# Expert weights split two tiles ahead on ScalarE, GpSimd's two subtractions between its scatters

**Profile.** One profiled execution on the slowest core, in us unless ns is written; L12 is line 12 of the kernel. 1 busy time (PEld: TensorE's weight loads), 2 busy tenths in 40 slices (PEclk: granted clock), 3 DMA queues, 4 the chain that ended last, 5 costly groups with the idle time before them and its releaser, 6 DMA issues. The chain is left out here.

```text
span 4436.4 us, 57084 instructions
## 1 busy us (share of the span) xinstructions
PE 3239.1 (73%) x13088; PEld 2134.9 (48%) x13088; DVE 3233.8 (73%) x6833; ACT 2337.3 (53%) x4455; POOL 2626.2 (59%) x2935
## 2 busy tenths in 40 slices
PE   3288888888888888733741799989989999314773
PEld 2133344444344343223530477877877788313553
DVE  4489999999999999874532487877877888642554
ACT  2154555555555555312630487777777778104663
POOL 1155555555555555555641788778778776374553
PEclk6688998999899999855875799999999999657886
DMA  1233333333233333232213000000000000222223
GB/s 58 69 97 102 93 108 103 95 99 99 92 92 109 106 99 94 82 107 72 91 58 110 4 5 8 12 5 8 12 6 8 12 1 8 57 50 81 87 91 141
DMA packets 210587, 291.88 MB, mean 66 GB/s; under 512 B 30707, under 2 KB 162483, under 8 KB 210260
## 3 DMA queue, kind: packets, MB, share of 16 engines
q1 hardware_dynamic: 140684, 187.14, 14.8%
q10 hardware_dynamic: 51656, 82.52, 5.1%
q0 software_dynamic: 17920, 18.79, 1.5%
HBM read 183.42 MB, written 108.68 MB: 66 GB/s over the span
## 5 line engine op out<-in xcount | busy, mean ns | idle before, releaser
L744 POOL TENSOR_TENSOR mb_dbu<-mb_du,mb_bb 128x375 f32<-128x375 f32 x1024 | 934.3, 915 | 734.7 <-DVE mb_hs L825 632.7
L593 PE MATMUL mb_py<-mb_hc,mb_ident 128*128 128x375 f32 x2048 | 948.7, 568 | 227.3 <-DVE mb_hc L817 118.9
L706 ACT ACTIVATE mb_da<-mb_dt,mb_a_neg 128x375 f32<-128x375 f32 x1024 | 585.6, 575 | 650.5 <-DVE mb_hs L825 626.1
L593 PEld LDWEIGHTS mb_py<-mb_hc,mb_ident 128*128 128x128 f32 x2048 | 377.0, 210 | 540.0 <-DVE mb_hc L817 341.6
L2055 POOL TENSOR_TENSOR at_pr<-at_pr,at_gs 125x750 f32<-125x750 f32 x384 | 551.8, 1437 | 30.1
L817 DVE TENSOR_TENSOR mb_hc<-mb_hs,mb_cb 128x375 f32<-128x375 f32 x1024 | 534.0, 523 | 48.8 <-PE mb_cb L582 48.1
L825 DVE TENSOR_TENSOR_SCAN mb_hs<-mb_da,mb_hs,mb_dbu 128x375 f32<-128x375 f32 x512 | 507.3, 991 | 46.5 <-ACT mb_da L706 46.0
L825 DVE TENSOR_TENSOR_SCAN mb_hs<-mb_da,mb_dbu 128x375 f32<-128x375 f32 x512 | 474.6, 929 | 18.2 <-issue 11.7
L1974 DVE TENSOR_REDUCE at_mx<-at_sc 125x1 f32<-125x750 f32 x384 | 357.7, 931 | 154.4 <-PE at_sc L1760 153.7
L1966 DVE TENSOR_TENSOR at_plo<-at_pt,at_phi 125x375 fp32r<-125x375 f32 x768 | 383.9, 541 | 71.7 <-ACT at_phi L1861 65.8
L1457 DVE TENSOR_TENSOR f_lo<-f_raw,f_hi 128x512 fp32r<-128x512 f32 x200 | 220.3, 1101 | 255.8 <-ACT f_hi L1423 254.6
(11 more groups left out here) (240 smaller groups left out, 6215.2 us busy)
## 6 DMA issues: line engine op xcount, KB each, us to landing
mb_bb<-brow SPq DMA_DIRECT2D x128, 750.0 KB, 5.1
xs<-mb_zero ACTq DMA_DIRECT2D x32, 1560.0 KB, 6.2
f_wraw<-in_f_W SPq DMA_DIRECT2D x50, 512.0 KB, 3.6
f_xr<-xs SPq DMA_DIRECT2D x50, 260.0 KB, 2.7
n_h<-h SPq DMA_DIRECT2D x24, 375.0 KB
h<-n_h ACTq DMA_DIRECT2D x24, 375.0 KB
mb_xs<-xln SPq DMA_DIRECT2D x16, 375.0 KB, 5.6
mix<-mb_ost ACTq DMA_DIRECT2D x32, 187.5 KB, 1.9
```

The costliest lines, as they stand in the source:

```text
L593: nc.tensor.matmul(py[:, c, 0:H], ident[:], hc[:, j % 4], start=(n == 0), stop=(n == D_STATE - 1)).then_inc(summed, 1)
L706: nc.scalar.activation(da[:, j % 2, 0:H], dt[:, d, c, k * H:(k + 1) * H], ACT.Exp, scale=a_neg[:, d, c, n:n + 1]).then_inc(da_ready, 1)
L744: nc.gpsimd.tensor_tensor(dbu[:, j % 4], du[:, d, c, k * H:(k + 1) * H], bb[:, g % 4, n % BN], ALU.mult).then_inc(dbu_ready, 1)
```

**Starting point.**

| | us |
|---|---|
| median of three runs | 4443.49 |
| lowest, highest | 4432.95, 4445.76 |
| the profiled execution | 4438.1 |
| its span in the trace | 4436.4 |
| TensorE busy in the span | 3239.1 (73%) |
| VectorE busy | 3233.8 (73%) |
| ScalarE busy | 2337.3 (53%) |
| GpSimd busy | 2626.2 (59%) |

**Computes.**

```python
# x: tokens of one expert; W1[e]: 128 x 512, W2[e]: 512 x 128
h = gelu(x @ W1[e] + b1[e])
y = h @ W2[e] + b2[e]      # times the gate in layer 1, added to the residual stream
```

**Patch.** ScalarE prepares three tiles of weights before the first step instead of two, and afterwards makes the high part of W1 for a tile at the last step two tiles ahead (behind that step's `gelu` and `high`, ahead of `take_y`), and that of W2 one step later. GpSimd makes the W1 rest of tile i + 3 behind the second scatter of tile i, and the W2 rest behind the fourth.

```diff
@@ scalar
-            for i in range(2):
+            for i in range(3):
                 split_w(i, 0)
                 split_w(i, 1)
             take_x(0)
...
                     gelu(u)
                     high(u)
-                if u % J == 0 and 0 < u // J and u // J + 1 < NTL:
-                    split_w(u // J + 1, 0)
+                if u % J == 0 and 1 < u // J and u // J + 1 < NTL:
+                    split_w(u // J + 1, 1)
                 if u % J == 1 and u // J + 1 < NTL:
                     take_x(u // J + 1)
-                if u % J == 2 and 0 < u // J and u // J + 1 < NTL:
-                    split_w(u // J + 1, 1)
+                if u % J == 3 and 0 < u // J and u // J + 2 < NTL:
+                    split_w(u // J + 2, 0)
                 if (u - LAG) % J == 0 and 0 <= (u - LAG) // J - 1 < NTL:
                     take_y((u - LAG) // J - 1)
@@ gpsimd
                         oob_is_err=False).then_inc(y_sent[i % 3], 16)
-                if i + 3 < NTL:
-                    split_w(i + 3, 0)
-                    split_w(i + 3, 1)
+                    if s % 2 and i + 3 < NTL:
+                        split_w(i + 3, s // 2)
```

**Estimate beforehand.** The prediction took a loop through GpSimd to bound the mixture-stage tiles, and ScalarE after the change: 4443 - 104 (45 tiles x 2.3) + 7 (longer start) = 4346 us, range 4315 to 4390, with a chance of 0.91 faster.

**Effect.** The edit saved 1.7% of the run time.

The changed kernel took 4364.41 us (median of four runs, 4359.13 to 4372.31) against 4439.22 us for the kernel before in the same series: a ratio of 0.9833, 95% interval 0.9808 to 0.9858. That is 75 us less, inside the predicted range, where the prediction's sum had 97 us.

A forecast was written before the change was run, and what follows sets the result against it.

The forecast's parts named there:

- GpSimd's chain bounds the tile in the two mixture stages: In the two mixture stages a loop through GpSimd sets the tile's length, a period of 11.13 us.
- The W1 rest comes 2.6 us earlier: On GpSimd, the W1 subtraction placed behind the second scatter gives its result 2.6 us earlier in each tile.
- The W2 subtraction ends as late as before, but its result is wanted only three steps into the tile: On GpSimd, the W2 subtraction stays behind the fourth scatter and ends as late, but is wanted only three steps in.
- ScalarE bounds the tile after the change, at about 8.8 us: In the mixture stages ScalarE, 7.8 us busy per tile, bounds it next; with gaps and hand-overs about 8.8 us.
- A gain of 2.3 us in each of 45 tiles, 104 us: Fifty mixture-stage tiles less the first ones leave about 45, each gaining 2.3 us: 104 us.
- A longer start, 7 us in both stages: ScalarE waits for the third tile's weights before the first x: a 3.6 us landing per stage, about 7 us.
- The way to the other side, ScalarE standing for the weights' landing in every tile: Weights landing in 7 us stall ScalarE ahead of y's copy: tile about 11.5 us, total about 4465; chance slower 0.04.

**Why the prediction was right, and where its sum was not.**

**The main cause.** A loop through GpSimd sets the length of a tile in the two mixture stages: TensorE transposes a tile's result (the turn), VectorE copies it, GpSimd scatters it with four DMAs and makes the rest of another tile's W1 (what the copy of W1 to the narrower type leaves out), and with that TensorE begins that tile. The change takes two scatters out of the way of the W1 subtraction (5.17 to 2.55 us from the first scatter to it, in the second stage), and the kernel went from 4439.22 to 4364.41 us. About half of those 2.6 us was given back within the same loop: the copy that starts the next scatters came 1.68 us behind the turn in place of 0.27. It stands behind the subtraction `f_lo` (the rest of a step's hidden units) in VectorE's order, and GpSimd's W2 subtraction now runs beside that `f_lo` and holds it, in the tile shown for 2.09 us in place of 0.69. The hold makes 1.09 us of the delay in the mean, the order of the two the other 0.60. With VectorE's copy put ahead of `f_lo`, and nothing else changed, which takes both away, the kernel took 4293.75 us.

- *GpSimd's chain bounds the tile in the two mixture stages.* Right. With ScalarE's part of the change alone (the weights' copies to the narrower type made earlier) and GpSimd's order as before, the time was 4441.14 us (1.0011 of before, 0.9998 to 1.0024); with GpSimd's order alone it was 4361.87 us, the whole gain. ScalarE's part of the change brought nothing that could be measured.
- *The W1 rest comes 2.6 us earlier.* Right for the stretch it was worked out for: 5.17 to 2.55 us in the second stage, 5.27 to 2.35 us in the first.
- *The W2 subtraction ends as late as before, but its result is wanted only three steps into the tile.* This is the step that failed. It asked who waits for the result and not whom the instruction holds while it runs. In the kernel before the rows for this were there: an `f_lo` beside the two subtractions took 2.90 us. It cost the copy nothing there, because the next turn came after them: none of the 44 `f_lo` ahead of a copy was held. Before, the W2 subtraction began 2.8 us ahead of the turn's start (median of the second stage); now it begins 0.64 us behind it, and 40 of the 44 are held, in the mean of all for 1.09 us in the second stage and 0.91 us in the first.
- *ScalarE bounds the tile after the change, at about 8.8 us.* Wrong for the changed kernel. Its tiles took 9.86 and 9.53 us with ScalarE busy 40.78 of 50 us, and TensorE still stood 97.0 us for the W1 rest. With VectorE's copy put first ScalarE came close to full, 48.95 of 50 us at tiles of 8.04 us in the second stage; that it sets the tile there isn't shown, for TensorE begins each tile 0.10 us behind a VectorE instruction that GpSimd holds. In the first stage, at 8.03 us, it is GpSimd that goes from instruction to instruction without a wait for another engine.
- *A gain of 2.3 us in each of 45 tiles, 104 us.* Too large: 11.53 to 9.86 us is 1.67 us in the second stage, 11.56 to 9.53 is 2.03 us in the first. Errors partly cancelled. The tile after was put at 8.8 us, about 0.7 to 1.1 too low, and the tile before was read off a single one of 11.13 us where the mean was 11.5. And the sum has no term for TensorE's clock: 0.55 and 0.72 us of the tile's loss are TensorE's own work, more of it at 2.4 GHz. Without that, an estimate from the other two terms is 2.62 - 1.41 = 1.21 and 2.92 - 1.51 = 1.41 us a tile. That the total came as near to the sum as it did, 75 us against 97, is in part luck.
- *A longer start, 7 us in both stages.* Right in kind and size: 3.19 + 2.55 = 5.74 us from ScalarE's first split to the first up matmul.
- *The way to the other side, ScalarE standing for the weights' landing in every tile.* The wait did appear, 41 us in 28 waits between the stages' first matmuls and their ends, but it was slack. With ScalarE's order of before it was gone and the time was 4361.87 us; with the copy of y put ahead of the early split it was 4360.17 us.

The hold itself: in all 444 rows of the seven kernels in which a VectorE subtraction of these stages took over 0.9 us, one or two of GpSimd's run beside it, and VectorE's ends 0.55 or 0.56 us behind the end of GpSimd's (4168.64 + 2.09 against 4168.86 + 1.31; with both of GpSimd's in a row 4158.70 + 3.71 against 4159.34 + 2.51). GpSimd's own kept 1.26 to 1.33 us throughout. Those held have two inputs in SBUF (`f_raw` and `f_hi`; `f_xa` and `f_xh`). The copy, which in the second stage reads PSUM and a broadcast from SBUF, ran inside a subtraction in 0.69 us when it was put first (4158.45, the subtraction from 4158.41 to 4159.72). The rest of x in the first stage, made from PSUM and one SBUF input, also took 0.69 us where it met two subtractions at the stage's start (2074.58 in the kernel before).

The Trainium skill's page "SBUF — State Buffer", section "SBUF: two separate sides", says that VectorE and GpSimd contend for one pair of SBUF ports, that it is an exclusive lock for the whole instruction, and that on VectorE's side an operation with two SBUF inputs takes it against a GpSimd operation that reads SBUF. By that, `f_lo` (two SBUF inputs) waits out the subtraction and the copy doesn't; the trace agrees with both, 2.09 us against 0.69 us undisturbed, and 0.69 us for the copy inside a subtraction. The Trainium skill's page gives the pair to whichever starts first; the records here show held instructions whose start lies 0.22 and 0.64 us ahead of the subtraction's, and the records are what the text goes by.

What stays open: the profile's spans of GpSimd are rough, and some `f_lo` whose start lies 0.57 us ahead of a subtraction's ran undisturbed in 0.69 us, while others from 0.2 to 0.66 us ahead were held. So how far the start of a held instruction in the records is the start of its work wasn't settled.

**What to carry to other kernels.**

When work is moved on GpSimd, look not only at who waits for its result but at what VectorE does beside its new place: an elementwise GpSimd instruction of 1.3 us made a VectorE subtraction of 0.69 us take 2.09 us here, and everything behind that in VectorE's order came later with it. An instruction that releases the critical engine belongs ahead of one that can be held and has slack; here that order alone was worth 71 us (4364.41 to 4293.75 us), about as much as the change itself. A new wait that shows in the profile (28 landings, 41 us) can still cost nothing; taking it away is the test.

**What the runs showed that was not expected.**

- A held VectorE instruction lasts until 0.56 us behind the subtraction's end, even if its record starts ahead of the subtraction's (by 0.22 us in one row, 0.64 us in another, 0.66 us at most).
- Two subtractions in a row hold one VectorE instruction through both: the rest of x took 3.31 us in the median and 3.71 us at most, against 0.69 us.
- TensorE's mean granted clock was higher where its waits between tiles were shorter, in windows of 50 us of the same stage: 0.83 of 2.4 GHz before, 0.90 after the change, 1.00 with the copy ahead of `f_lo`. With that, 0.55 and 0.72 us of what a tile lost by the change were TensorE's own work at more of the higher clock. That the shorter waits raised the clock wasn't tested by itself.
